# Low-rank adapters of three layers: stacked fp32r pairs replaced by fp32 products in quarters of the array

**Trace summary.** The page is one execution under the profiler, slowest core; times in us unless marked ns, Lnnn a source line. Parts: engine busy times, 40 slices in busy tenths (PEclk is TensorE's granted clock), DMA queues, the critical chain, the costliest instruction groups (busy, mean ns, idle before and its releaser), DMA issues.

```text
span 282.9 us, 4213 instructions
## 1 busy us (share of the span) xinstructions
PE 272.7 (96%) x1333; PEld 226.6 (80%) x1333; DVE 211.0 (75%) x298; ACT 135.7 (48%) x201; POOL 149.8 (53%) x230
## 2 busy tenths in 40 slices
PE   5999999999999998999999999999999999999993
PEld 4776888888888877888888888888888888888881
DVE  2785897787999699998876887858559459655372
ACT  4753253436379463745555555535275345333232
POOL 0144798276200898798659443308799653444200
PEclk9999999999999999999999999999999999999998
DMA  6965842842025024455334333005962321424003
GB/s 159 391 199 160 204 120 79 222 130 73 2 70 167 0 76 109 139 160 148 92 94 127 112 85 116 3 0 134 240 185 76 111 77 37 111 62 162 0 0 148
DMA packets 18815, 32.41 MB, mean 115 GB/s; under 512 B 5354, under 2 KB 7018, under 8 KB 18410
## 3 DMA queue, kind: packets, MB, share of 16 engines
q1 hardware_dynamic: 17898, 30.65, 37.5%
q0 software_dynamic: 896, 1.51, 2.2%
HBM read 29.53 MB, written 4.85 MB: 121 GB/s over the span
## 4 chain that ended last, share of the span: by engine, by line
PE 57%; DVE 1%; ACT 0%; DVEq 0%; issue 0%
PE bank L425 16%; PE bank L424 16%; PE bank L426 16%; PE bank L436 4%; PE bank L443 4%; DVE x_sum L1147 1%; PE bank L804 1%; DVE xc L1076 0%; ACT xc L821 0%; PE bank L775 0%; PE bank L770 0%; PE bank L810 0%; DVEq L69 0%
## 5 line engine op out<-in xcount | busy, mean ns | idle before, releaser
L1516 POOL TENSOR_TENSOR s<-s,s 128x512 f32<-128x512 f32 x11 | 16.7, 1517 | 50.5 <-ACT s L925 50.5
L1442 POOL TENSOR_TENSOR wraw<-wraw 128x256 f32<-128x256 f32 x33 | 35.5, 1091 | 0.9
L424 PE MATMUL bank<-actv,dns 128*128 128x512 f32 x88 | 34.5, 392 | 0.0
L425 PE MATMUL bank<-actv,dns 128*128 128x512 f32 x88 | 34.5, 392 | 0.0
L426 PE MATMUL bank<-actv,dns 128*128 128x512 f32 x88 | 34.2, 389 | 0.0
L1076 DVE TENSOR_TENSOR dns<-dn_raw,dns 128x512 fp32r<-128x512 f32 x22 | 15.8, 720 | 21.0 <-ACT dns L821 20.9
L821 ACT ACTIVATE dns<-dn_raw 128x512 fp32r<-128x512 f32 x22 | 13.8, 628 | 29.9 <-PE bank L426 22.6
L1076 DVE TENSOR_TENSOR ws<-wraw,ws 128x1792 fp32r<-128x1792 f32 x11 | 24.7, 2247 | 2.3 <-ACT ws L821 2.3
L1490 POOL CAST adn<-adn_raw 128x64 fp32r<-128x64 f32 x22 | 8.9, 403 | 25.4 <-PE bank L436 25.4
L821 ACT ACTIVATE ws<-wraw 128x1792 fp32r<-128x1792 f32 x11 | 18.7, 1697 | 4.9 <-POOL wraw L1442 3.2
L1492 POOL CAST adn<-adn_raw 128x64 fp32r<-128x64 f32 x44 | 20.9, 502 | 0.0
(11 more groups left out here) (189 smaller groups left out, 758.7 us busy)
## 6 DMA issues: line engine op xcount, KB each, us to landing
wraw<-in_w SPq DMA_DIRECT2D x22, 256.0 KB, 2.9
gs_raw<-b_tiles SPq DMA_DIRECT2D x44, 128.0 KB, 2.7
dn_raw<-in_w SPq DMA_DIRECT2D x22, 256.0 KB, 2.7
x_sum<-in_xt SPq DMA_DIRECT2D x8, 256.0 KB, 6.6
out_t<-x_sum SPq DMA_DIRECT2D x8, 256.0 KB, 2.4
b_tiles<-in_l2b SPq DMA_DIRECT2D x8, 176.0 KB
w_raw<-in_w SPq DMA_DIRECT2D x4, 256.0 KB, 6.5
w_raw<-in_w SPq DMA_DIRECT2D x1, 1024.0 KB, 8.9
```

The source lines that it names most:

```text
L424: nc.tensor.matmul(psum, w_hi_, x_hi_, start=start, stop=False, skip_group_check=True)
L425: nc.tensor.matmul(psum, w_hi_, x_lo_, start=False, stop=False, skip_group_check=True)
L1442: return nc.gpsimd.tensor_tensor(out_, a, b, ALU.subtract)
L1516: nc.gpsimd.tensor_tensor(s5, s5, s7, ALU.add).then_inc(s57_done, 1)
```

**Starting point.**

| What | Value |
|---|---|
| median of 3 executions | 284.48 us (284.11 to 284.56) |
| profiled execution, its own time | 284.6 us |
| its span | 282.9 us |
| TensorE matmul busy | 272.7 us, 96%, 1333 instructions |
| VectorE busy | 211.0 us, 75%, 298 instructions |
| ScalarE busy | 135.7 us, 48%, 201 instructions |
| GpSimd busy | 149.8 us, 53%, 230 instructions |
| VectorE busy between 70 and 80 us | 9.97 us |
| TensorE busy between 266 and 283 us | 11.80 of 17 us |
| granted TensorE clock, mean | 0.997 |
| moved by DMA | 32.41 MB, mean 115 GB/s |

**Task.**

```python
# layer 1
base_out = jnp.einsum('bti,oi->bto', x, W) + b
lora_h = jnp.einsum('bti,bir->btr', x, lora_As[adapter_mapping])
out = base_out + jnp.einsum('btr,bro->bto', lora_h, lora_Bs[adapter_mapping]) * 2.0
# layer 2, F = 1376
def lora_add(base, inp, A, B):
    t = jnp.einsum('bri,bni->bnr', A[idx], inp)
    return base + jnp.einsum('bor,bnr->bno', B[idx], t) * 0.5
gate = lora_add(x @ W_gate.T, x, A_gate, B_gate)
up = lora_add(x @ W_up.T, x, A_up, B_up)
act = jax.nn.silu(gate) * up
out = lora_add(act @ W_down.T, act, A_down, B_down)
# layer 3
Bx = jnp.einsum('bni,bri->bnr', x, B[adapter_ids])
out = jnp.einsum('bnr,bor->bno', Bx, A[adapter_ids])
```

**Change tried.** A, B and x enter the adapters of layers 1, 3 and down raw, as fp32. t of one sequence is made in 32 columns of the array (16 of them used) and lands in 32 partitions; four sequences lie side by side. One scaling by VectorE (128x128) replaces mask, split and stack. The product with B takes 32 rows of the array per sequence, in four rounds of four matmuls, each of which writes another bank; a round waits for the round before it. The rounds stand between the large products. t of down is made for all 11 blocks of F at once, after tiles 2 and 3 of down, and no longer within each tile. The stacked copies of A and B, their trips through DRAM and the splits of x after u 4 and 5 are gone; B and the later A are gathered by GpSimd's queue. In the end t of u 7 is made of raw x, its first two of four feature blocks ahead of the last down product.

```diff
-T_ORDER = (2, 3, 4, 6, 5)
+T_ORDER = (2, 3, 4, 5, 6, 7)
-BANK_T_DOWN = (0, 4)
+BANK_T = {2: 0, 3: 4, 4: 0, 5: 3, 6: 4, 7: 1}
+        t_rows = {u: t_own[:, (u - 2) % 4 * P:((u - 2) % 4 + 1) * P] for u in T_ORDER}
 # TensorE
+            def t_of(u, a_of, x_of_sequence, n):
+                psum = bank[BANK_T[u]]
+                for k in range(n):
+                    for i in range(HB):
+                        last = nc.tensor.matmul(psum[i * PR:i * PR + R, 0:P], a_of(k, i), x_of_sequence(k, i),
+                                                start=k == 0, stop=k == n - 1, skip_group_check=True,
+                                                tile_position=(0, PR * i))
+                return last
+            def adapter_round(u, r, bank_of_block, b, done=None, start=False):
+                if r == 0:
+                    pe.wait_ge(t_scaled, t_made(u))
+                else:
+                    pe.wait_ge(round_done, (KD - 1) * (u - 2) + r)
+                for i in range(HB):
+                    o = (i + r + 1) % KD
+                    last = nc.tensor.matmul(bank[bank_of_block(o)][:, i * P:(i + 1) * P],
+                                            b[i * PR:i * PR + R, u % 2, blk(o)], t_rows[u][i * PR:i * PR + R, :],
+                                            start=start and r == 0, stop=r == KD - 1, skip_group_check=True,
+                                            tile_position=(PR * i, 0))
...
+                if r < KD - 1:
+                    last.then_inc(round_done, 1)
 # layer 1
-                t_of_x(bank[2 + h], a1_stack, h, lambda k, c: x_split[u][:, c, k, :]).then_inc(t_done, 1)
...
+                for j, o in enumerate((range(KD), PAIRED)[h]):
                     for k in range(KD):
-                        product(bank[BANK_OUT + o][:], w1v[:, 0, k, blk(o)], w1v[:, 1, k, blk(o)], *x_of(u, k), k == 0, False)
-                    if j == 1:
-                        adapter1(order[0])
-                    if j > 0:
-                        adapter1(o)
+                        if j == 0:
+                            adapter_round(u, k, lambda o: BANK_OUT[u] + o, b1, start=True)
+                        last = product(bank[BANK_OUT[u] + o][:], w1v[:, 0, k, blk(o)], w1v[:, 1, k, blk(o)], *x_of(u, k),
+                                       False, k == KD - 1)
+                    last.then_inc(block_done, 1)
+                    if h == 0 and j == 0:
+                        pe.wait_ge(x_added, 2 * KD)
+                        t_of(3, a_of_x(0, 1), x_of_sequence(1), KD).then_inc(t_done, 1)
 # down and the first half of layer 3
-            for m in range(1, NF):
-                down_t(m)
-                down_blocks(m)
...
+            for m in range(TILES - 2):
+                if m == 7:
+                    pe.wait_ge(bdn_in, BATCH * 16)
+                    down_blocks(m, lambda r: adapter_round(4, r, lambda o: BANK_DOWN[0][o], bdn))
+                elif m == NF + 1:
+                    down_blocks(m, lambda r: adapter_round(5, r, lambda o: BANK_DOWN[1][o], bdn))
+                elif m == NF + 5:
+                    pe.wait_ge(b3_in, BATCH * 16)
+                    down_blocks(m, lambda r: adapter_round(6, r, lambda o: BANK_LAST + o, b3, early_done, start=True))
+                else:
+                    down_blocks(m)
+                if m == 2:
+                    pe.wait_ge(adn_in, BATCH * 16)
+                    pe.wait_ge(act_done, 2 * NF)
+                    pe.wait_ge(silu0_done, NF)
+                    t_of(4, adn_of(0), act_of_sequence(0), NF).then_inc(t_done, 1)
+                elif m == 3:
+                    t_of(5, adn_of(1), act_of_sequence(1), NF).then_inc(t_done, 1)
+                elif m == NF + 2:
+                    pe.wait_ge(x_added, KD * 5)
+                    pe.wait_ge(a3_in, BATCH * 16)
+                    t_of(6, a_of_x(1, 0), x_of_sequence(0), KD).then_inc(t_done, 1)
 # the end
             last_blocks(0)
             last_blocks(1)
-            t_stacked(5)
-            down_adapter(1, 0)
-            down_adapter(1, 1)
             last_blocks(2)
-            down_adapter(1, 2)
             down_block(TILES - 2, 3)
+            pe.wait_ge(x_added, added(5, 1))
+            t7(0)
+            t7(1)
+            down_block(TILES - 1, 3).then_inc(block_done, 1)
+            pe.wait_ge(x_added, added(5, 2))
+            t7(2)
             pe.wait_ge(early_added, KD)
+            x_to_psum(2, 0, HB)
             pe.wait_ge(x_added, added(5, 3))
-            t7(3, True)
...
+            t7(3).then_inc(t_done, 1)
+            for r in range(KD):
+                x_to_psum(3, r, r + 1)
+                if r == 0:
+                    pe.wait_ge(t_scaled, t_made(7))
+                else:
+                    pe.wait_ge(round_done, (KD - 1) * 5 + r)
+                for i in range(HB):
+                    o = (i + r + 1) % KD
+                    last = nc.tensor.matmul(bank[BANK_LAST + o][:, i * P:(i + 1) * P], b3[i * PR:i * PR + R, 1, blk(o)],
+                                            t_rows[7][i * PR:i * PR + R, :], start=r == 0 and o not in X_IN_PSUM,
+                                            stop=r == KD - 1, skip_group_check=True, tile_position=(PR * i, 0))
...
 # VectorE
-            def mask_t(u, scale):
-            def lo_t(u):
+            def scale_t(u, scale):
+                ve.wait_ge(t_done, t_made(u))
...
+                v.tensor_scalar_mul(t_rows[u], bank[BANK_T[u]][:, 0:P], scale).then_inc(t_scaled, 1)
 # GpSimd
-            for m in range(4):
-                place_adn(m)
-            pool.wait_ge(up0_part, NF)
-            pool.wait_ge(a3_in, 16)
-            place_a(1, a3_stack, a3_placed)
-            for m in range(4, TILES):
-                place_adn(m)
+            pool.wait_ge(gate0_done, NF)
+            gather(pool, l2b, 1, b_rows(bdn), bdn_in, NF * 2 * P, NF * 2 * P + D)
+            gather(pool, l3a, 2, a_cols(a_raw[1], KR), a3_in)
+            gather(pool, l3b, 2, b_rows(b3), b3_in)
```

More of the change, by code:

```diff
@@ L196, in build @@
             sem(n) for n in ("x0_hi", "x0_lo", "a0_hi", "a0_lo", "b0_hi", "b0_lo", "w0_hi", "w0_lo", "w1_hi", "w1_lo"))
[L197 to L201, removed]
+        a_cast, agu_placed = sem("a_cast"), sem("agu_placed")
         logits_summed, logits_copied, logits_done, ratio_ready, exp_done, gates_ready = (
@@ L227, in build @@
             sem(n) for n in ("u2_done", "gate1_done", "up0_done", "up1_done", "silu0_done", "silu1_done", "act_done"))
-        act_hi, act_lo, dn_hi, dn_lo, down_done, t_added = (
-            sem(n) for n in ("act_hi", "act_lo", "dn_hi", "dn_lo", "down_done", "t_added"))
+        act_hi, act_lo, dn_hi, dn_lo, down_done = (
+            sem(n) for n in ("act_hi", "act_lo", "dn_hi", "dn_lo", "down_done"))
         router_raw = stage_ab[:, WR0:B00].rearrange("p (k e) -> p k e", k=KD)
@@ L255, in a_cols, with b_rows, t_made, wait_down_done @@
             return lambda b: dst[:, b * n:(b + 1) * n]
[L257 to L263, removed]
+        def b_rows(dst):
+            return lambda b: dst[b % HB * PR:b % HB * PR + R, b // HB, :]
+        def t_made(u):
+            return T_ORDER.index(u) + 1
+        def wait_down_done(eng, m):
+            if m == NF - 1:
+                eng.wait_ge(block_done, KD * 5)
             else:
-                eng.wait_ge(t_added, m + 1 - m // NF)
+                eng.wait_ge(down_done, m + 1 if m < NF else m)
         def added(u, o):
@@ L372, in _ @@
             load_wgu(0)
[L373 to L379, removed]
             gather_b2()
@@ L386, in _ @@
                 load_gs(f)
[L387 to L404, removed]
-            for m in range(4, TILES):
+            for m in range(TILES):
                 load_dn(m)
@@ L445, in lora_out, with a_of_x, x_of_sequence @@
                 return done
[L447 to L450, removed]
+            def t_of(u, a_of, x_of_sequence, n):
[6 more added lines that the diff above has]
+                return last
+            def a_of_x(n, h):
+                return lambda k, i: a_raw[n][:, (HB * h + i) * KR + k * R:(HB * h + i) * KR + (k + 1) * R]
+            def x_of_sequence(h):
+                return lambda k, i: x_sum[:, k, h * HT + i * P:h * HT + (i + 1) * P]
+            def adapter_round(u, r, bank_of_block, b, done=None, start=False):
[9 more added lines that the diff above has]
+                                            tile_position=(PR * i, 0))
+                    if done is not None and r == KD - 1:
+                        last.then_inc(done, 1)
+                if r < KD - 1:
+                    last.then_inc(round_done, 1)
             def t_of_x(psum, a_, h, x_k):
@@ L500, in _ @@
             for _ in range(WARM_UP):
-                nc.tensor.matmul(bank[BANK_OUT + KD - 1][:], warm[:, 0:P], warm, start=True, stop=True, skip_group_check=True)
+                nc.tensor.matmul(bank[BANK_OUT[0] + KD - 1][:], warm[:, 0:P], warm, start=True, stop=True, skip_group_check=True)
```

(171 more changed lines are left out.)

196 lines of the change are left out of this document (35 added, 161 removed).

**Predicted.** The prediction took TensorE, busy 96% of the span, as the bound: 284.5 - 11.8 (matmuls) + 2 (rounds) - 3 (end) + 2.5 (waiting for VectorE) = 274.2 us, with a range from 267.5 to 281.5.

**Outcome.** Slower: a run takes 0.66% more time than it did.

The changed kernel takes 286.08 us (median of 6 executions, 285.29 to 287.27) where the kernel before takes 284.52 us beside it: a ratio of 1.0066, 95% interval 1.0046 to 1.0086. It was forecast at 274.2 us with a range of 267.5 to 281.5.

The account below looks back on a forecast made before the run.

Parts of the forecast that it names:

- TensorE bounds the kernel: Whole kernel: TensorE is busy 96% of the span and carries the chain of waits, except at the end.
- The price of one fp32 matmul: New products in quarters of the array: 0.09 us per fp32 matmul of 128 columns, 22.3 us for 248 in series.
- four exact ones: Four exact matmuls among the old work removed, counted at 0.86 us on top of 23.3 us.
- the case of no overlap: The 248 new fp32 matmuls run one after the other: 22.3 us, nothing gained; with cheap rounds, near the range's upper end.
- Whether quarters overlap: New fp32 matmuls in array quarters: partly overlapping, about 0.05 us each, 12.4 us, so 11.8 us saved.
- The 24 us of old matmuls: Removed fp32r matmuls of t and B at 0.119 us each, plus the four exact ones: 24.2 us.
- Twenty rounds at 0.1 us each, 2 us back: Rounds amid full-array matmuls, each waiting on the round before: 0.1 us extra each, 2 us lost.
- 3 us gained at the end: After the last adapter: raw x and t mostly made earlier shorten the end by 3 us beyond the matmuls.
- The 4.1 us: At the end, from the last adapter's end to the first t matmul: 4.1 us in two add, split, split sequences.
- 2.5 us lost to VectorE in layer 2: VectorE, busy setting layer 2's operands, makes TensorE wait away part of its layer 1 gain: 2.5 us lost.
- The way to the other side: Strongest rival: no quarter overlap, 20 rounds at 0.3 us, B's weight loads no longer hidden: 285.6 us; chance of slower 0.07.

**Why the prediction was wrong.**

The main cause of the outcome is the product of t with B in 32-row quarters: 20 rounds of four fp32 matmuls between the large products cost 0.64 us each, 12.8 us, where the old stacked fp32r products cost 4.7 us. These 8.1 us ate the 7.2 us that the new way of making t saved; about 0.8 us more in the last stage and a delay of 0.3 to 1.3 us at the start came on top, less about 0.5 us gained elsewhere. With the rounds of layer 1 and down left out, the kernel took 275.52 us, 10.6 us less than the changed kernel's 286.08 us.

- **TensorE bounds the kernel.** Right. VectorE, ScalarE and GpSimd lost 17.3, 11.9 and 42.3 us of busy time, and the kernel did not get faster.
- **The price of one fp32 matmul.** Read from the wrong rows. The prediction took 0.09 us for 128 columns from four transposes, which are one record each. An fp32 product is two: the "four exact ones" at the end of the kernel before, 0.86 us in all, were two products of 256 columns, 0.43 us each, so 128 columns cost 0.215 us by themselves, and 248 in series would have cost 53 us, not 22.3. That the case of no overlap looked harmless, "nothing gained", came from this misreading. Even by the forecast's own terms that case, with cheap rounds, came to 284.5 - 1.9 + 2 - 3 + 2.5 = 284.1 us, above the 281.5 us at which the range ended.
- **Whether quarters overlap.** Estimated at 0.05 us a matmul, "partly". The figure was nearly right by luck, as it was built on the 0.09 us: against 0.215 us the quarters overlap almost fully. t took 0.057 us a matmul (44 in 2.52 us), about a quarter of 0.215. The 16 products of one adapter took 1.11 us, 0.069 us each, once each sequence had a bank of its own and no waits. The 24 us of old matmuls were counted rightly at 0.119 us each.
- **Twenty rounds at 0.1 us each, 2 us back.** This is the step that failed. A round was priced at 4 x 0.05 + 0.1 = 0.3 us and cost 0.64: 0.10 us to enter, 0.11 us to leave, and 0.43 us for eight records, of which 0.12 us belongs to the start of the group, by the line through t's groups of 8, 32 and 88 records (0.34, 1.00 and 2.52 us). Over 20 rounds the 0.34 us that were missing are 6.8 us, the largest part of the miss. With the four rounds of an adapter back to back the ratio was 1.0036 against 1.0066, with overlapping intervals: a round then takes 0.55 us instead of 0.43. With every sequence in a bank of its own, and so without waits between the rounds, the four fell from 2.56 to 1.32 us and the kernel to 280.98 us. The edges were left out of t as well: with them, and with 0.057 for 0.05, t of layers 1, 3 and down cost 9.0 us where 136 x 0.05 = 6.8 us was forecast. The Trainium skill, in "TensorEngine Tiling (Array Packing)", Key Properties, says that a change of the tiling mode drains TensorE. The trace agrees: 0.10 us ahead of each round, and behind it the same 0.11 us that a large matmul costs behind an idle time of TensorE.
- **3 us gained at the end.** Missed, and the second largest part: with the matmuls that left this stage the forecast made it 5.6 us shorter (2.6 and 3), and it shortened by 0.12 us (16.94 to 16.82), although it had lost the 0.95 us of an adapter that now stands earlier. The 4.1 us from 269.1 to 273.3 us in the chain of waits were no idle time of TensorE, nor did they lie between the last adapter and the first matmul of t: adapter products still ran at 272.67 us, and the first four matmuls of the last t at 271.50 us. The chain is the path that was latest at each step; the timeline has TensorE at work there, but for 0.21 us. And the new end changes between quarters and the whole array again and again, 0.42 to 0.43 us for each turn.
- **2.5 us lost to VectorE in layer 2.** Missed: gate and up took 122.15 us before and 122.06 us after. TensorE gained nothing in layer 1 (27.63 and 28.12 us, with one t made ahead of it on top) that could have been lost. And the step itself doesn't hold: with the rounds left out, layer 1 took 22.98 us, and gate and up still took 122.03 us. That VectorE was busy for 9.97 of 10 us there didn't mean that TensorE waited for it.
- **Not foreseen: a collision at the start.** Without the placing of A, GpSimd begins its sums 6 us earlier (30.4 us for 36.3) and meets VectorE's short routing operations. One of them took 2.46 us for 0.19 in one profile, and TensorE waited 1.33 us for the additions behind it; in a second profile it was another operation, 1.89 us, and TensorE lost 0.56 us at the transposes of the gates. With GpSimd's sums held back both delays of TensorE were gone, and the ratio was 1.0042, against 1.0066 and 1.0068 without, with overlapping intervals: by the profiles a contribution of 0.3 to 1.3 us, not the main cause. The Trainium skill, in "SBUF — State Buffer", Who interferes with whom, says that a VectorE instruction with two SBUF inputs contends with a GpSimd instruction that reads SBUF; both stretched operations are of that form and lie across GpSimd's sums, which agrees.
- **The way to the other side.** The prediction's strongest rival was 0.3 us per round "for changing between quarters and the whole array and for its wait", with quarters that don't overlap, 285.6 us. Its first half was the right mechanism; the chances were 0.90 for faster and 0.07 for slower. Its second half was not so, and that its sum lay near the 286.08 us is luck: by it t of layers 1, 3 and down would cost 136 x 0.09 = 12.2 us, 3.2 us too much, and the last stage would shorten by 4.3 us, which was 0.12 us.

**What to carry to other kernels.**

Packing small matmuls into parts of the array paid where many of them stand in one block without waits between them (44 products of t: 5.2 to 2.7 us), and was lost where they are spread in fours between full-array matmuls (16 products of an adapter: 0.95 to 2.56 us). A block alone isn't enough: the same 16 in one block without waits took 1.32 us. Price a packed group as entry plus exit plus matmuls, and look at whether its parts have to wait for one another: the rounds, and the waits between them, keep the four sequences from writing one PSUM bank at the same time; no run here tried it without that. Count an fp32 product by its records before taking a price from a row. Before counting a wait out of the chain as a gain, look in the timeline whether the bounding engine is idle there.

**What the runs showed of the hardware.**

- Groups of column-tiled fp32 matmuls (16 weight columns, 128 token columns) take 0.12 us plus 0.0275 us per record: 8 in 0.34, 32 in 1.00, 88 in 2.52 us. The granted clock was 1.00 there.
- Entering and leaving the tiled array costs 0.10 and 0.11 us on top, for groups of rows (32 x 128) and of columns (128 x 32). The 0.11 us stands behind an idle time of TensorE in the whole array as well (0.34 us for 0.23 from one large matmul to the next).
- An fp32 product is two matmul records; 256 columns in the whole array took 0.43 us, 512 columns of fp32r 0.23 us.
- Row-tiled groups of eight records took 0.43 us at 128 by 128 columns, 0.35 us with 32 weight columns and 0.36 us with 32 token columns; 32 records without waits took 1.11 us. What within TensorE sets this isn't settled.
- A small VectorE operation (0.19 us) was stretched about tenfold (1.63 to 2.46 us in six profiles) while GpSimd summed in SBUF, and which one was hit changed between executions.
